# Feed-forward phase two in another unit order, and five transfers or steps moved, in a four-phase two-layer network on 8 cores

## The diff under test

- Phase f = 1, group 0: the order of units is chunk by chunk over blocks 0 to 2, and then block 3 for all chunks; it was block by block. The other phases keep theirs.
- The loads of that group: chunk 0 still waits for the 62nd projection of the first attention; chunk 1 waits for the last Q transpose (`d_qt` 256), and chunk h from 2 on for unit 1 + 3(h - 2) of the phase. Before, chunks 0 to 3 waited for projection 62 and 4 and 5 for projection 64. The group's down weights stand behind chunk 5 in the queue, as before.
- Phase f = 3: chunks 4 and 5 wait for the last transpose of P (`d_pt` 256) instead of the last scores (`p_s` 64).
- Second attention: for the last tile of each block (c = 3) P times V of the tile before stands behind the two Q projections of the next block, on TensorE and on VectorE.
- First attention: ScalarE's copy of the state for tile 14 stands behind the two V evictions of tile 15.

```diff
-    def ffn_order():
-        for b in range(4):
-            for h in range(6):
-                yield 0, h, b
+    def ffn_order(f):
+        if f == 1:
+            for h in range(6):
+                for b in range(3):
+                    yield 0, h, b
+            for h in range(6):
+                yield 0, h, 3
+        else:
+            for b in range(4):
+                for h in range(6):
+                    yield 0, h, b
...
-            if i:
+            if i and c < 3:
                 if i >= 2:
                     e.wait_ge(S["v_r1"], i - 1)
                 pv(i - 1)
@@
                 qproj(j + 1, 2 * c, bank(6))
                 qproj(j + 1, 2 * c + 1, bank(7))
+            if c == 3:
+                e.wait_ge(S["v_r1"], i - 1)
+                pv(i - 1)
...
-            sb_copy(t)
+            if t < 14:
+                sb_copy(t)
             vev("v0", t + 1)
             vev("v1", t + 1)
+        sb_copy(14)
...
-            if i:
+            if i and c < 3:
                 pvres(i - 1)
             if j < 3:
                 qev(j + 1, 2 * c, bank(6))
                 qev(j + 1, 2 * c + 1, bank(7))
+            if c == 3:
+                pvres(i - 1)
...
-        for h in range(2 if f == 1 and g == 0 else 0, 6):
+        for h in range(6):
             k = 24 * f + 6 * g + h
             if g:
-                e.wait_ge(S["p_u"], 96 * f + LAST[6 * g - 6 + h])
+                e.wait_ge(S["p_u"], 96 * f + LAST[f][6 * g - 6 + h])
             elif f == 1:
-                e.wait_ge(S["p_q"], 62 if h < 4 else 64)
+                if h == 0:
+                    e.wait_ge(S["p_q"], 62)
+                elif h == 1:
+                    e.wait_ge(S["d_qt"], 256)
+                else:
+                    e.wait_ge(S["p_u"], 97 + 3 * (h - 2))
...
             elif f == 3:
-                e.wait_ge(S["p_s"], 64)
+                e.wait_ge(S["d_pt"], 256)
...
-        e.wait_ge(S["p_q"], 62)
-        for h in range(2):
-            e.dma_start(out=u(GU[1] + h * 2048, 2048), in_=gu_h[0][h, :, :],
-                        max_dma_last_dim=8192).then_inc(S[f"gu{h}"], 16)
```

More of the change, by code:

```diff
@@ L178, in ffn_order @@
             yield 3, i
[L180 to L183, removed]
+    ORDER = [tuple(ffn_order(f)) for f in range(4)]
+    UNITS = [[w for w in o if len(w) == 3] for o in ORDER]
+    NUNIT = [{w: i + 1 for i, w in enumerate(q)} for q in UNITS]
+    LAST = [[max(n[(k // 6, k % 6, b)] for b in range(4)) for k in range(24)] for n in NUNIT]
     FSTART = (0, 0, 1, 0)
@@ L211, in ffn_freed @@
             return
-        w = ORDER[use - 3]
+        w = ORDER[f][use - 3]
         if len(w) == 3:
-            e.wait_ge(S["v_h"], 96 * f + NUNIT[w])
+            e.wait_ge(S["v_h"], 96 * f + NUNIT[f][w])
         else:
@@ L271, in pe_ffn @@
                 pe_turn(e, i, 6 + i % 2)
-        for use, w in enumerate(ORDER):
+        for use, w in enumerate(ORDER[f]):
             if f == 1 and use < 3 or f == 3 and use == 0:
@@ L288, in pe_ffn @@
                 e.wait_ge(S["wd"], 16 * (4 * f + g + 1))
-                e.wait_ge(S["v_h"], 96 * f + NUNIT[(g, 5, b)])
+                e.wait_ge(S["v_h"], 96 * f + NUNIT[f][(g, 5, b)])
                 for half in range(2):
@@ L420, in pe_l0 @@
         ffn_freed(e, 1, 0)
-        pe_gate(e, 1, 0, ORDER[0])
+        pe_gate(e, 1, 0, ORDER[1][0])
         scores(15, 0)
-        pe_up(e, 1, 0, ORDER[0])
+        pe_up(e, 1, 0, ORDER[1][0])
         heads(15, 0)
@@ L427, in pe_l0 @@
         ffn_freed(e, 1, 1)
-        pe_gate(e, 1, 1, ORDER[1])
+        pe_gate(e, 1, 1, ORDER[1][1])
         heads(15, 1)
         scores(15, 2)
-        pe_up(e, 1, 1, ORDER[1])
+        pe_up(e, 1, 1, ORDER[1][1])
         wo("o1", 14)
@@ L434, in pe_l0 @@
         ffn_freed(e, 1, 2)
-        pe_gate(e, 1, 2, ORDER[2])
-        pe_up(e, 1, 2, ORDER[2])
+        pe_gate(e, 1, 2, ORDER[1][2])
+        pe_up(e, 1, 2, ORDER[1][2])
         wo("o0", 15)
@@ L538, in pe_l1 @@
                 qproj(j + 1, 2 * c + 1, bank(7))
+            if c == 3:
+                e.wait_ge(S["v_r1"], i - 1)
+                pv(i - 1)
         e.wait_ge(S["a_p"], 64)
-        pe_gate(e, 3, 0, ORDER[0])
-        pe_up(e, 3, 0, ORDER[0])
+        pe_gate(e, 3, 0, ORDER[3][0])
+        pe_up(e, 3, 0, ORDER[3][0])
         e.wait_ge(S["v_r1"], 15)
@@ L571, in act_silu @@
     def act_silu(e, f, use, w):
-        un = 96 * f + NUNIT[w]
+        un = 96 * f + NUNIT[f][w]
         e.wait_ge(S["p_gate"], un)
@@ L656, in act_l0 @@
             ln("q1", t + 1)
-            sb_copy(t)
+            if t < 14:
+                sb_copy(t)
             vev("v0", t + 1)
             vev("v1", t + 1)
+        sb_copy(14)
         act_rs(e, 45)
         e.wait_ge(S["v_sp"], 64)
-        act_silu(e, 1, 0, ORDER[0])
-        act_silu(e, 1, 1, ORDER[1])
-        act_silu(e, 1, 2, ORDER[2])
+        act_silu(e, 1, 0, ORDER[1][0])
+        act_silu(e, 1, 1, ORDER[1][1])
+        act_silu(e, 1, 2, ORDER[1][2])
         act_rs(e, 46)
@@ L685, in act_l1 @@
                 act_rs(e, 80 + i - 1)
-        act_silu(e, 3, 0, ORDER[0])
+        act_silu(e, 3, 0, ORDER[3][0])
     def scalar_prog(e):
@@ L884, in dve_l0 @@
         den(15, 0)
-        dve_mult(e, 1, 0, ORDER[0])
+        dve_mult(e, 1, 0, ORDER[1][0])
         mask(15, 1)
@@ L893, in dve_l0 @@
         norm(15, 1)
-        dve_mult(e, 1, 1, ORDER[1])
+        dve_mult(e, 1, 1, ORDER[1][1])
         res("o1", 14)
@@ L899, in dve_l0 @@
         stats(14)
-        dve_mult(e, 1, 2, ORDER[2])
+        dve_mult(e, 1, 2, ORDER[1][2])
         dve_apply(e, 46)
@@ L978, in dve_l1 @@
         e.wait_ge(S["d_pt"], 256)
-        dve_mult(e, 3, 0, ORDER[0])
+        dve_mult(e, 3, 0, ORDER[3][0])
         e.wait_ge(S["a_p"], 64)
@@ L1004, in pool_group @@
         l = f // 2
-        for h in range(2 if f == 1 and g == 0 else 0, 6):
+        for h in range(6):
             k = 24 * f + 6 * g + h
             if g:
-                e.wait_ge(S["p_u"], 96 * f + LAST[6 * g - 6 + h])
+                e.wait_ge(S["p_u"], 96 * f + LAST[f][6 * g - 6 + h])
             elif f == 1:
-                e.wait_ge(S["p_q"], 62 if h < 4 else 64)
+                if h == 0:
[4 more added lines that the diff above has]
+                    e.wait_ge(S["p_u"], 97 + 3 * (h - 2))
             elif f == 2:
-                e.wait_ge(S["p_u"], 96 + LAST[18 + h])
+                e.wait_ge(S["p_u"], 96 + LAST[1][18 + h])
             elif f == 3 and h < 4:
@@ L1073, in turns @@
                     e.wait_ge(S["p_u"], 96 * (0, 1, 2)[(p - 1) // 2 if p < 4 else 2]
-                              + NUNIT[(3, 5, i // 4)])
+                              + NUNIT[0][(3, 5, i // 4)])
                 if n >= 20:
```

## The computation

```python
# x: (8, 2048, 1024) float32; one batch element per core
x = x + 0.5 * ffn0(layernorm(x))     # feed-forward phase f = 0
x = x + attn0(layernorm(x))          # linear attention: softplus feature map, 16 heads, running state
x = x + 0.5 * ffn0(layernorm(x))     # f = 1
x = x + 0.5 * ffn1(layernorm(x))     # f = 2
x = x + attn1(layernorm(x))          # one head of width 1024, softmax over 2048 keys
x = x + 0.5 * ffn1(layernorm(x))     # f = 3

def ffn(x, w_gate, w_up, w_down):    # hidden size 3072, integer weights times 1/127
    h = silu(x @ w_gate.T) * (x @ w_up.T)
    return h @ w_down.T
```

## Where the time went without the edit

| what | value |
|---|---|
| time of the profiled execution | 2729.83 us |
| its span (core 0, the slowest) | 2728.3 us |
| lowest of 3 timed runs | 2729.64 us |
| spans of the 8 cores | 2718.8 to 2728.3 us |
| TensorE busy | 2630.6 us (96%) |
| VectorE, ScalarE, GpSimd busy | 1084.6 (40%), 506.5 (19%), 71.0 us (3%) |
| mean granted clock of TensorE | 0.99 |
| DMA from issue to landing, median | gate/up chunk 5.6 us; down weights 13.9 us; transpose of XT 3.1 us; other transposes 3.3 us |
| time of one XT transpose in SyncE's queue around the last phase's start, median | 1.28 us |
| 806 to 846 us (end of the first attention) | TensorE busy 20.89 of 40 us, granted clock 0.79, DMA engines 93% busy |
| 2188 to 2224 us (end of the second attention) | TensorE busy 27.53 of 36 us, granted clock 0.86, DMA engines 70% busy |

### Profiler output for the unedited kernel

The page is one execution under the profiler, slowest core; times in us unless marked ns, Lnnn a source line. Parts: engine busy times, 40 slices in busy tenths (PEclk is TensorE's granted clock), DMA queues, the critical chain, the costliest instruction groups (busy, mean ns, idle before and its releaser), DMA issues.

```text
span 2728.3 us, 35429 instructions; the slowest of 8 cores (2718.8 to 2728.3 us)
## 1 busy us (share of the span) xinstructions
PE 2630.6 (96%) x12803; PEld 1210.7 (44%) x13056; DVE 1084.6 (40%) x1681; ACT 506.5 (19%) x964; POOL 71.0 (3%) x125
## 2 busy tenths in 40 slices
PE   6999999989997999999999999999999989999999
PEld 2444444434443444444444444444544434444444
DVE  4332234567882223234523232454244432322323
ACT  3301101234442110102210111120111121011010
POOL 0000000000000000000000000000000000000000
PEclk9999999999998999999999999999999999999999
DMA  8241414333344231312834241411011372212122
GB/s 195 47 70 32 77 24 70 55 63 63 65 82 71 47 47 24 54 25 34 97 54 70 39 70 32 77 24 24 17 31 26 67 118 47 39 32 47 24 58 89
DMA packets 203863, 151.87 MB, mean 56 GB/s; under 512 B 171184, under 2 KB 171312, under 8 KB 203696
## 3 DMA queue, kind: packets, MB, share of 16 engines
q0 software_dynamic: 30064, 90.19, 20.7%
q1 hardware_dynamic: 173632, 59.40, 10.9%
HBM read 189.41 MB, written 8.39 MB: 72 GB/s over the span
## 4 chain that ended last, share of the span: by engine, by line
PE 90%; DVE 4%; DMA 3%; issue 2%; SPq 1%; DVEq 0%; POOLq 0%
PE P L261 23%; PE P L252 23%; PE P L292 23%; PE P L338 5%; PE P L524 4%; PE P L512 4%; PE P L489 2%; PE P L453 2%; PE P L349 1%; PE P L468 1%; DVE SM L703 1%; DMA R<-x 1%; DMA U<-U 1%; DMA XT<-U 1%; DVE R L748 1%
## 5 line engine op out<-in xcount | busy, mean ns | idle before, releaser
L252 PE MATMUL P<-XT,U 128*128 128x512 bf16 x3007 | 726.9, 382 | 20.2 <-DMA XT<-U 8.3
L261 PE MATMUL P<-XT,U 128*128 128x512 bf16 x3012 | 724.1, 381 | 3.1
L292 PE MATMUL P<-U 128*128 128x512 bf16 x3011 | 664.1, 379 | 3.2
L727 DVE TENSOR_TENSOR U<-U,P 128x512 bf16<-128x512 bf16 x384 | 264.0, 688 | 976.7 <-PE P L261 942.7
L576 ACT ACTIVATE U<-P 128x512 bf16<-128x512 f32 x384 | 229.1, 597 | 1632.3 <-PE P L252 1629.2
L252 PEld LDWEIGHTS P<-XT,U 128*128 128x128 bf16 x3072 | 301.2, 98 | 381.4 <-issue 26.0
L261 PEld LDWEIGHTS P<-XT,U 128*128 128x128 bf16 x3072 | 301.4, 98 | 366.1 <-issue 6.9
L292 PEld LDWEIGHTS P<-U 128*128 128x128 bf16 x3072 | 300.4, 98 | 362.7
L748 DVE SCALAR_TENSOR_TENSOR R<-P,R 128x1024 f32<-128x1024 f32 x256 | 312.6, 1221 | 313.7 <-PE P L292 313.5
L338 PE MATMUL P<-U,XT 128*128 128x512 bf16 x751 | 176.6, 384 | 14.2 <-DVE U L790 10.7
L703 DVE BATCH_NORM_STATS2 SM<-R 128x6 f32<-128x512 f32 x192 | 123.1, 683 | 16.1 <-DMA R<-x 9.2
(11 more groups left out here) (73 smaller groups left out, 912.7 us busy)
## 6 DMA issues: line engine op xcount, KB each, us to landing
U<-gu_h POOLq DMA_DIRECT2D x96, 512.0 KB, 5.6
U<-dn_h POOLq DMA_DIRECT2D x16, 1536.0 KB, 13.9
R<-x SPq DMA_DIRECT2D x16, 512.0 KB, 18.8
y<-R SPq DMA_DIRECT2D x16, 512.0 KB, 2.7
U<-wv_h POOLq DMA_DIRECT2D x2, 2048.0 KB, 25.1
U<-wq_h POOLq DMA_DIRECT2D x1, 2048.0 KB, 25.9
U<-wk_h POOLq DMA_DIRECT2D x1, 2048.0 KB, 25.7
U<-wo_h POOLq DMA_DIRECT2D x1, 2048.0 KB, 15.4
```

Source lines behind the costliest of these rows:

```text
L252: m = e.matmul(ffn_pair(f, use)[:, 0:512], u(c + dc * 128, 128), XT[:, dc * T + b * 512:dc * T + b * 512 + 512], start=dc == 0, stop=dc == 7)
L261: m = e.matmul(ffn_pair(f, use)[:, 512:1024], u(c + dc * 128, 128), XT[:, dc * T + b * 512:dc * T + b * 512 + 512], start=dc == 0, stop=dc ...
L292: m = e.matmul(pr[:, half * 512:half * 512 + 512], u(hid(f, g, h, b) + (i % 4) * 128, 128), u(WD[f] + h * 1024 + half * 512, 512), start=h ...
L727: e.tensor_tensor(u(hid(f, *w), 512), u(TMP + (un % 3) * 512, 512), ffn_pair(f, use)[:, 512:1024], op=ALU.mult).then_inc(S["v_h"], 1)
```

## Timing with the edit

The edit saved 0.81% of the run time.

Over 20 executions of each kernel, the changed kernel takes 0.9919 of the time of before, 95% interval 0.9891 to 0.9948: about 22 us less, of 2729.64 us. Its lowest time is 2702.22 us, its median 2706.53 us.

The account below looks back on a forecast made before the run. TensorE was taken to bound the kernel, busy 2630.6 of 2728.3 us, so only idle time could be won: 15 + 1.7 + 1.5 + 6.8 + 1.5 + 3.4 = 29.9 us, giving 2700 us, 8 times in 10 between 2688 and 2719.

Parts of the forecast that it names:

- Main cause: End of the first attention: with one chunk load in flight, nearly all of TensorE's 16.31 us wait goes, counted as 15 us.
- Second term: Start of the last phase: XT transposes without two chunk loads beside them, 6.8 us of wait and about 1.5 us for clock.
- Third term: Second attention: TensorE's waits for Q in three places, 3.4 us, go with the earlier Q units.
- first term: End of the first attention: 15 us of wait, 1.7 us of clock and about 1.5 us for ScalarE's V eviction go.

## Afterwards

### Why the prediction was right in its main part and wrong in one

The forecast was 2700 us, 29.9 us less than before, from three places; the ratio of the two kernels gives 0.81% less, about 22 us, and the median of the changed kernel is 2706.53 us. Direction and main cause held; one of the three terms had the wrong sign.

**Main cause, as forecast.** The change is faster because the weight loads of the second and the last feed-forward phase no longer lie on top of the DMA transposes that TensorE waits for. From the first gate of phase two to its first down unit the kernel went from 115.85 to 94.81 us (medians of the 8 cores); with only the six loads released as before it took 115.23 us again, and on its slowest core TensorE waited 18.5 us for K and Q. Forecast were 18.2 us (15 of wait, 1.7 of clock, 1.5 for ScalarE's eviction); it was 21.0. The wait was sized too low: 15 us was taken from the 16.31 us of one core, but the cores of before waited 15.9 to 22.1 us, 18.8 in the median, and all of it went. The forecast also put the wait down to K's transpose, 13.15 us in the queue. The last to land was Q's, held back behind K's and then itself 14.3 us on its way among the loads. The eviction was sized too high: TensorE still waits 1.53 us for it, against 1.97 on the slowest core before, so the later state copy gave 0.4 us. ScalarE now idles 1.15 us until TensorE's last V projection is done, and then the eviction itself takes 0.60 us; nothing of its own stands in between any more. That no wait for weights would come with the new order also held: none of the eight cores waited for a chunk in this stretch. Block by block, with the loads spaced, the same stretch took 102.10 us, with three waits for chunks on the slowest core.

The Trainium skill, page "DMA: Bandwidth & Descriptors", section "Issuing engines are not separate DMA queues", says that DMAs started by ScalarE, SyncE or GpSimd run on the same 16 engines and interleave. By that rule a load in GpSimd's queue can slow a transpose in SyncE's, and the traces agree: K's transpose stood 13.15 us in the queue beside six chunks, 2.28 us beside one.

**Second term, near in the sum, off in its parts.** Loads of chunks 4 and 5 of the last phase behind the last transpose of P: 8.3 us forecast (6.8 of wait, 1.5 of clock), 7.4 measured (98.97 to 91.56 us, from the end of P times V of tile 14 to the last phase's first down unit), and 98.65 us with these two loads put back alone. The wait was again taken from one core, here the one with the longest (8.31 us). On the median core it went from 6.5 to 1.7 us, 4.8 instead of 6.8 us. The lower clock cost more than forecast, 2.4 instead of 1.5 us, as the 8 up matmuls behind the 8 gate ones were slow too. The two misses offset each other, which is luck.

**Third term, the step that failed.** The forecast counted 3.4 us for the three waits of TensorE for Q in the second attention, "which go with the earlier Q units". They went, but the second attention's tile loop became 3.3 us longer, 259.54 to 262.85 us: 6.7 us off. The forecast let the earlier units have no other effect. The Q units are not only something that TensorE's next scores wait for; the last of them also releases four chunk loads of the last phase. Moved ahead of P times V of tile 10, it released them at 2123.6 us, 0.8 us before the transpose of P of tile 11, which landed after 16.6 us. In the kernel before, this transpose was issued 6 us ahead of the loads and landed in 4.3 us. TensorE now waited for P, 1.9 to 5.5 us over the eight cores, and on seven of them the next 32 matmuls ran slower. On core 0 the three waits gave back 3.8 us, P came 4.8 us late and the matmuls took 2.35 us more: +3.3 us. Two runs settle it. With the Q units back in their old place the stretch took 259.54 us. With the new place kept and the four loads held until that transpose had landed it took 255.71 us, so the 3.4 us are there to be had, and 0.4 more (each wait of 1.12 us cost 1.28 us between the starts of the matmuls around it). The forecast asked what the loads that it moved would lie beside; it did not ask that of the loads whose release moved along with the Q units.

The prices of the three terms now add up to -21.0 - 7.4 + 3.3 = -25.1 us, beside the 25.5 us between the slowest cores of the two traces. The first term was forecast 2.8 us too small, which hides part of the 6.7 us of the third; that too is luck. The about 22 us of the ratio are not taken apart further; 25.1 us lie within its interval (14 to 30 us).

### What to carry to other kernels

Before moving a piece of work, list the semaphores that it raises and every transfer that waits for one: an earlier unit may release a burst of loads onto a transfer with a deadline. Where weight loads and DMA transposes share the engines, release loads behind the last transpose that something waits for, and choose the order of units so that a new chunk is wanted seldom enough. Read a wait on all cores: at the end of the first attention the slowest core's 16.3 us stood for waits of up to 22.1 us, and at the end of the second its 8.3 us was the longest of all, with 6.5 us in the median.

### What the runs showed of the hardware

- A 128x2048 transpose within SBUF that landed in 4.3 us with no load beside it landed in 16.6 us when four 512 KB loads were issued around it (from 0.8 us before to 1.0 us after its issue), and in 14.2 to 17.8 us on the other seven cores. The loads themselves landed in 7.0 to 14.0 us. A transpose issued about 11 us behind the last of four such loads, in the kernel before, landed in 6.3 us.
- A short wait can cost more than its length. Granted clock of TensorE after, in the wait for P and in the matmuls behind it (busy time, records, clock, DMA share, GB/s):

```profile
2130.00:2137.00 7.00, 6.77 (x31) 1.00 1.07 187
2137.00:2141.10 4.10, 0.00 (x0) 0.77 0.89 175
2141.10:2150.40 9.30, 9.28 (x32) 0.73 0.31 58
2150.40:2157.00 6.60, 6.55 (x31) 1.00 0.00 0
```

The mean of 0.73 over the 9.3 us is partly the 1.2 GHz level and partly 2.4 GHz, and costs 2.4 us. Behind waits of 7.42 and 8.31 us the first 8 matmuls took 3.57 us instead of 1.89. Waits of about 2 us came out both ways: behind one of 2.10 us (core 6) the 8 matmuls took 1.89 us, behind one of 1.96 us (core 4 of the same execution) 3.35 us:

```profile
2191.10 3.35 PE L261 MATMUL P<-XT,U 128*128 128x512 bf16 x8 [1.96 <-DMA XT<-U]
```

The Trainium skill, page "TensorE: Matmul & The Clock Gate", section "Part 1: The HAM clock gate", says that an idle array falls to 1.2 GHz; the rows agree for the waits of 4.3 us and more.
